# A graph-attention and LSTM kernel on one core: the prologue's loads, statistics and bias work reordered

## The diff under test

All of x is loaded ahead of the other large loads on SyncE's queue; the LSTM's weights, which ACT's queue loaded beside x, follow x on SyncE's queue, ahead of the adjacency. DVE takes the statistics of one group ahead, two blocks after each of the first four norms of a group, in place of a whole group at a time, and its loop over norms is written out. The scaling of weights stands after groups 4, 5 and 6; the small tables and zero fills stand at the start. The waits for t and s, their loads back, and the bias work with its row sums move from the first block into the second, so that the end of the first block waits for none of them.

```diff
+                sp.dma_start(wih[:, :, :], w_ih_t.rearrange("(k p) g -> p k g", p=P)).then_inc(row_loaded, 16)
+                sp.dma_start(whh[:, :, :], w_hh_t.rearrange("(k p) g -> p k g", p=P)).then_inc(row_loaded, 16)
+                sp.dma_start(fb[:, 0, :], fw.to_broadcast([P, D])).then_inc(row_loaded, 16)
+                sp.dma_start(fb[:, 1, :], bw.to_broadcast([P, D])).then_inc(row_loaded, 16)
+                sp.dma_start(BL, b_lin.rearrange("(o g) -> o g", o=1).to_broadcast([P, 2])).then_inc(row_loaded, 16)
+                sp.dma_start(wl[:, :, :], w_lin_t.rearrange("(k p) g -> p k g", p=P)).then_inc(row_loaded, 16)
+                sp.dma_start(gates[:, :], b_ih.rearrange("(o g) -> o g", o=1).to_broadcast([P, G4])).then_inc(bias_loaded, 16)
+                sp.dma_start(xp[:, :], b_hh.rearrange("(o g) -> o g", o=1).to_broadcast([P, G4])).then_inc(bias_loaded, 16)
...
-                                 t_line[q * COLS:(q + 1) * COLS].rearrange("(o n) -> o n", o=1).to_broadcast([R, COLS])
-                                 ).then_inc(t_loaded, 16)
-                s_ig = s_line.rearrange("(g i l) -> i g l", g=SETS, l=L)
-                for q in range(SETS):
-                    sp.dma_start(s_perm[q * R:(q + 1) * R, :, 0:WARM], s_ig[:, :, OFF:L]).then_inc(line_loaded, 16)
-                    sp.dma_start(s_perm[q * R:(q + 1) * R, :, WARM:L], s_ig[:, :, 0:OFF]).then_inc(line_loaded, 16)
-                sp.wait_ge(t_loaded, 16 * SETS)
-                sp.wait_ge(line_loaded, 32 * SETS)
-
             @block.scalar
             def _(act):
                 act.dma_start(w_sb[:, :, 0:D], w_gnn.rearrange("(k p) d -> p k d", p=P)).then_inc(w_loaded, 16)
...
-                act.dma_start(wih[:, :, :], w_ih_t.rearrange("(k p) g -> p k g", p=P)).then_inc(row_loaded, 16)
-                act.dma_start(whh[:, :, :], w_hh_t.rearrange("(k p) g -> p k g", p=P)).then_inc(row_loaded, 16)
-                act.dma_start(gates[:, :], b_ih.rearrange("(o g) -> o g", o=1).to_broadcast([P, G4])).then_inc(row_loaded, 16)
-                act.dma_start(xp[:, :], b_hh.rearrange("(o g) -> o g", o=1).to_broadcast([P, G4])).then_inc(row_loaded, 16)
-                act.dma_start(fb[:, 0, :], fw.to_broadcast([P, D])).then_inc(row_loaded, 16)
-                act.dma_start(fb[:, 1, :], bw.to_broadcast([P, D])).then_inc(row_loaded, 16)
-                act.dma_start(BL, b_lin.rearrange("(o g) -> o g", o=1).to_broadcast([P, 2])).then_inc(row_loaded, 16)
-                act.dma_start(wl[:, :, :], w_lin_t.rearrange("(k p) g -> p k g", p=P)).then_inc(row_loaded, 16)
...
-                rstd(0)
-                rstd(1)
-                for g in range(XL):
-                    if g + 2 < XL:
-                        rstd(g + 2)
-
-                    with pool.Fori(g * XB, (g + 1) * XB) as b:
+                def add(lo, hi):
+
+                    with pool.Fori(lo, hi) as b:
                         pool.wait_ge(wh_ready, b + 1)
                         hold(pool)
                         pool.wait_ge(part_ready, b + 1)
@@ -285,23 +269,52 @@
                         nc.gpsimd.tensor_tensor(part_sum, part_sum, wh[:, bass.ds(b, 1), 0:D].rearrange("p o d -> p (o d)"),
                                                 ALU.add).then_inc(part_ready, 1)
 
+                rstd(0)
+                for g in range(XL):
+                    add(max(0, g * XB - 6), g * XB + 2)
+                    if g + 1 < XL:
+                        rstd(g + 1)
+                add(L - 6, L)
+
...
-                def stats(g):
-
-                    blocks = range(g * XB, (g + 1) * XB)
-                    dve.wait_ge(x_loaded[g], 16 * SETS)
-                    for b in blocks:
-                        nc.vector.bn_stats(stat_all[:, 6 * b:6 * b + 6], x_all[:, b, 0:D]).then_inc(st_done, 1)
-                    for b in blocks:
-                        dve.wait_ge(st_done, b + 1)
-                        nc.vector.bn_aggr(mv_all[:, 2 * b:2 * b + 2], stat_all[:, 6 * b:6 * b + 6]).then_inc(ag_done, 1)
...
+                dve.wait_ge(consts, 8)
+                v.tensor_reduce(out=band[:, 0:R], in_=ident[:, :].rearrange("p (q i) -> p i q", q=SETS), axis=AX.X, op=ALU.add)
+                v.tensor_reduce(out=spread_of[:, :, 0], in_=ident[:, :].rearrange("p (q i) -> p q i", q=SETS), axis=AX.X,
+                                op=ALU.add).then_inc(table_step, 1)
+                v.memset(hT[:, :, :], 0.0)
+                v.memset(c2[:, :], 0.0)
+                v.memset(S2[:, :, :], 0.0)
...
+                def stat_at(b):
+
+                    v.bn_stats(stat_all[:, 6 * b:6 * b + 6], x_all[:, b, 0:D]).then_inc(st_done, 1)
+
+                def mean_at(b):
+
+                    dve.wait_ge(st_done, b + 1)
+                    v.bn_aggr(mv_all[:, 2 * b:2 * b + 2], stat_all[:, 6 * b:6 * b + 6]).then_inc(ag_done, 1)
...
                     dve.wait_ge(ag_done, (g + 1) * XB)
-                    nc.vector.tensor_scalar(rstd_all[:, g * XB:(g + 1) * XB],
-                                            mv_all.rearrange("p (b c) -> p b c", c=2)[:, g * XB:(g + 1) * XB, 1],
-                                            EPS, None, ALU.add).then_inc(rs_in, 1)
-
-                stats(0)
+                    v.tensor_scalar(rstd_all[:, g * XB:(g + 1) * XB],
+                                    mv_all.rearrange("p (b c) -> p b c", c=2)[:, g * XB:(g + 1) * XB, 1],
+                                    EPS, None, ALU.add).then_inc(rs_in, 1)
...
-                def norm_ahead(b, u):
-
-                    dve.wait_ge(hnT_mm, b + 1)
-                    hold(dve)
-                    norm(b + 2, u)
+                def next_norm(b, u):
+
+                    dve.wait_ge(hnT_mm, b - 1)
+                    norm(b, u)
 
                 dve.wait_ge(rs_done, 1)
                 norm(0, 0)
                 norm(1, 1)
-                stats(1)
                 for g in range(XL):
-                    if g + 2 < XL:
-                        stats(g + 2)
+                    first = max(2, g * XB)
+                    if g > 0:
+                        dve.wait_ge(rs_done, g + 1)
                     if g + 1 < XL:
-                        dve.wait_ge(rs_done, g + 2)
-                    with dve.Fori(g * XB // 2, ((g + 1) * XB - (2 if g == XL - 1 else 0)) // 2) as i:
-                        for u in range(2):
-                            norm_ahead(2 * i + u, u)
+
+                        dve.wait_ge(x_loaded[g + 1], 16 * SETS)
+                    for b in range(first, first + 4):
+                        next_norm(b, b % 2)
+                        if g + 1 < XL:
+                            ahead = (g + 1) * XB + 2 * (b - first)
+                            stat_at(ahead)
+                            stat_at(ahead + 1)
+                            mean_at(ahead)
+                            mean_at(ahead + 1)
+                    if g + 1 < XL:
+                        variances(g + 1)
+                    for b in range(first + 4, (g + 1) * XB):
+                        next_norm(b, b % 2)
+
+                    if g == 4:
+                        dve.wait_ge(row_loaded, 6 * 16)
+                    if g in (4, 5):
+                        t, scale = ((wih, 1.0), (whh, 0.5))[g - 4]
+                        for lo, hi, f in ((0, 2 * D, 0.5), (2 * D, 3 * D, 1.0), (3 * D, G4, 0.5)):
+                            if scale * f != 1.0:
+                                v.tensor_scalar(t[:, :, lo:hi], t[:, :, lo:hi], scale * f, None, ALU.mult)
+                    if g == 6:
+                        v.tensor_scalar(wl[:, :, :], wl[:, :, :], 0.5, None, ALU.mult)
+                        v.tensor_scalar(fb[:, :, :], fb[:, :, :], 0.5, None, ALU.mult)
 
                 dve.wait_ge(stT_mm, 1)
                 nc.vector.tensor_copy(st_out[0:L, :, :], ps_h[0:L, 0:2 * P].rearrange("p (a b) -> p a b", a=2)).then_inc(stT_ready, 1)
-
-                dve.wait_ge(row_loaded, 8 * 16)
-                for t, scale in ((wih, 1.0), (whh, 0.5)):
-                    for lo, hi, f in ((0, 2 * D, 0.5), (2 * D, 3 * D, 1.0), (3 * D, G4, 0.5)):
-                        if scale * f != 1.0:
-                            nc.vector.tensor_scalar(t[:, :, lo:hi], t[:, :, lo:hi], scale * f, None, ALU.mult).then_inc(wih_scaled, 1)
-                nc.vector.tensor_scalar(wl[:, :, :], wl[:, :, :], 0.5, None, ALU.mult)
-                nc.vector.tensor_scalar(fb[:, :, :], fb[:, :, :], 0.5, None, ALU.mult)
-                v = nc.vector
...
-                def follow(ins, k):
-                    ins.then_inc(bias_step, 1)
-                    dve.wait_ge(bias_step, k)
-
-                follow(v.tensor_tensor(gates[:, :], gates[:, :], xp[:, :], ALU.add), 1)
-                v.tensor_scalar(gates[:, 0:2 * D], gates[:, 0:2 * D], 0.5, None, ALU.mult)
-                follow(v.tensor_scalar(gates[:, 3 * D:G4], gates[:, 3 * D:G4], 0.5, None, ALU.mult), 2)
-
-
-                dve.wait_ge(row_sum_mm, 1)
```

(99 more changed lines are left out.)

## The computation

```python
x = x + gnn(layernorm(x), adj, W, a)      # x 8192 x 256, adj 8192 x 8192, f32
x = x + ffn(layernorm(x)[None], W_ih, W_hh, b_ih, b_hh, W_lin, b_lin, fw, bw)[0]
def gnn(h, adj, W, a):
    Wh = h @ W                            # 8192 x 256
    e = leaky_relu(Wh @ a[:256] + (Wh @ a[256:]).T, 0.2)
    attention = softmax(where(adj > 0, e, -9e15), axis=1)
    return elu(attention @ Wh)
def ffn(...):                             # LSTM over the rows, then logits, argmax,
    gates = x @ W_ih.T + b_ih + b_hh + h @ W_hh.T          # prefix and suffix sums
```

## The kernel as it stood

| | us |
|---|---|
| time, median of 3 runs (lowest, highest) | 2731.78 (2729.64, 2733.15) |
| the profiled execution's own time | 2733.56 |
| its span in the profile | 2731.9 |
| PE busy in the span | 2583.7 (95%) |
| DVE busy | 2386.6 (87%) |
| ACT busy | 2099.2 (77%) |
| POOL busy | 312.6 (11%) |

### Its profile

One profiled execution on the slowest core, in us unless ns is written; L12 is line 12 of the kernel. 1 busy time (PEld: TensorE's weight loads), 2 busy tenths in 40 slices (PEclk: granted clock), 3 DMA queues, 4 the chain that ended last, 5 costly groups with the idle time before them and its releaser, 6 DMA issues. The chain is left out here.

```text
span 2731.9 us, 40450 instructions
## 1 busy us (share of the span) xinstructions
PE 2583.7 (95%) x10904; PEld 1992.2 (73%) x10904; DVE 2386.6 (87%) x3616; ACT 2099.2 (77%) x3171; POOL 312.6 (11%) x474
## 2 busy tenths in 40 slices
PE   4769999999999999999999999999999999996994
PEld 3557777777777777777777777777777777773662
DVE  4589999999999999999999999999999999973886
ACT  2478888888888888888888888888888888862331
POOL 3400000000000000000021111111111111121000
PEclk9989999999999999999999999999999999998996
DMA  9145555555565555555555556555555665521444
GB/s 255 42 95 144 135 137 137 137 137 137 140 146 138 146 146 146 146 139 134 133 134 134 148 142 150 144 134 133 134 135 145 147 150 141 132 87 52 138 129 148
DMA packets 106915, 370.58 MB, mean 136 GB/s; under 512 B 24448, under 2 KB 57728, under 8 KB 73984
## 3 DMA queue, kind: packets, MB, share of 16 engines
q1 hardware_dynamic: 91104, 320.09, 48.8%
q0 software_dynamic: 13824, 46.15, 4.4%
q10 hardware_dynamic: 1952, 3.94, 0.5%
HBM read 315.49 MB, written 54.59 MB: 135 GB/s over the span
## 5 line engine op out<-in xcount | busy, mean ns | idle before, releaser
L934 PE MATMUL ps_o<-wh,turnd 128*128 128x257 f32 x8192 | 1848.1, 381 | 16.1 <-DVE turnd L776 16.0
L934 PEld LDWEIGHTS ps_o<-wh,turnd 128*128 128x128 f32 x8192 | 1535.5, 190 | 288.8 <-issue 47.6
L637 ACT ACTIVATE ex<-raw,small 128x512 f32<-128x512 f32 x1024 | 679.1, 712 | 166.4 <-DVE small L762 166.4
L641 ACT ACTIVATE raw<-raw,small 128x512 f32<-128x512 f32 x1024 | 678.1, 711 | 0.0
L739 DVE CUSTOM_DVE_ANT_0 raw<-t_sb,raw 128x2048 f32<-128x2048 f32 x256 | 583.7, 2281 | 94.8 <-ACT raw L627 88.1
L769 DVE TENSOR_TENSOR raw<-ex,raw 128x1024 f32<-128x1024 f32 x512 | 612.6, 1211 | 33.7 <-ACT raw L641 30.2
L627 ACT ACTIVATE raw<-raw,small 128x2048 f32<-128x2048 f32 x256 | 504.9, 1997 | 174.7 <-DMA raw<-adj 161.5
L776 DVE STREAM_TRANSPOSE turnd<-raw 128x2048 f32<-128x2048 f32 x256 | 590.1, 2305 | 2.9 <-PE ps_o L934 0.2
L955 PE MATMUL ps_g<-wih,xnT 128*128 128x512 f32 x512 | 232.5, 597 | 0.6 <-ACT xnT L652 0.6
L964 PE MATMUL ps_g<-whh,hT 128*128 128x512 f32 x512 | 230.2, 592 | 1.2 <-ACT xp L659 1.2
L955 PEld LDWEIGHTS ps_g<-wih,xnT 128*128 128x128 f32 x512 | 97.6, 191 | 98.2 <-issue 93.1
(11 more groups left out here) (182 smaller groups left out, 1769.1 us busy)
## 6 DMA issues: line engine op xcount, KB each, us to landing
raw<-adj SPq DMA_DIRECT2D x1024, 256.0 KB, 8.9
xp_dram<-xp POOLq DMA_DIRECT2D x64, 512.0 KB, 2.9
raw<-xp_dram SPq DMA_DIRECT2D x32, 512.0 KB, 3.4
wh<-x SPq DMA_DIRECT2D x32, 256.0 KB, 11.2
x_in<-x SPq DMA_DIRECT2D x64, 128.0 KB, 6.9
x_dram<-x POOLq DMA_DIRECT2D x64, 128.0 KB, 2.5
out<-wh SPq DMA_DIRECT2D x8, 1024.0 KB, 7.8
base_dram<-base POOLq DMA_DIRECT2D x32, 128.0 KB, 4.5
```

Of the source, the lines that this page charges most:

```text
L637: nc.scalar.activation(ex[:, h, g % 2, :], raw[:, u, g, c * W:(c + 1) * W], ACT.Exp, bias=BOUND1[u][:, g:g + 1], scale=1.0)
L641: last = nc.scalar.activation(piece, piece, ACT.Exp, bias=BOUND2[u][:, g:g + 1], scale=SLOPE)
L934: last = nc.tensor.matmul(ps_o[u][:, 0:D + 1], turnd[:, c % 2, b * P:(b + 1) * P], wh[:, c * BQ + b, 0:D + 1], start=c == 0 and b == 0, st ...
```

## Timing with the edit

New time over old: 0.9897, so faster.

The kernel after takes 2702.64 us (median of 4 runs, 2700.83 to 2703.77); the kernel before took 2731.23 us in the 4 runs set against it, and the ratio on record is 0.9897, with a 95% interval of 0.9885 to 0.991. In the 13 runs of the kernel before that belong to the experiments it took 2731.25 us (2728.63 to 2734.03), and this is "before" from here on: 28.6 us less by the medians. The two profiled executions are 31.9 us apart (2733.56 and 2701.71 us).

The account below looks back on a forecast made before the run. The prologue was taken as a chain of its own, ahead of 64 tiles bound by TensorE. 23 us up to the transposed columns plus 5 us to the first guard gave 2731.8 - 28 = 2704 us, range 2694 to 2716.

Parts of the forecast that it names:

- the prologue is a chain whose gain shifts the rest as a whole: Prologue: nothing of the second block begins before t is back, so its gain or loss shifts the 64 tiles behind.
- TensorE keeps 1.13 us a block where nothing stops it: Prologue, up to the transposed columns: two blocks take 2.26 us undisturbed, so the 62 blocks left need 70 us.
- the 16 us by which its last 62 blocks exceeded that pace before: Prologue before: the blocks took 86.0 us against 70; the missing 16 us are gaps for the next group's statistics.
- about 5 us of gaps and weight scaling: Prologue after the change: 5 us of remaining gaps and weight scaling, added to the 70 us of blocks.
- a norm with two blocks of statistics at 1.4 us of VectorE: Prologue: estimated 1.4 us of VectorE against 1.13 us of TensorE; the two buffers should swallow most of it.
- TensorE's first block would come at about 19 us: Start of the prologue: first block put at about 19 us, where before it came at 20.92 us.
- a first pair of blocks: Start of the prologue, behind TensorE's first block: 2 us of slow start were allowed.
- their forecast: End of the prologue's first part: columns transposed at about 98 us, 23 us earlier than before.
- the second block's first guard would come 9.5 us behind the columns: Columns to guard, waiting for t alone: 3.6 us to issue, 1.7 issuing, 4.5 to landing; 14.6 us before.
- The sum: Whole kernel: both parts together gain 28 us, so 2731.8 - 28 = 2704 us.
- 23 + 5: Gains: 23 us up to the transposed columns, 5 us from there to the second block's first guard.
- The feared way to a slower kernel: Tiles' loop: another phase with its adjacency loads loses half a us per tile, 32 us, about 2736 us; slower: 0.02.

## Review

### Why the prediction was right or wrong

The kernel took 2702.64 us where 2704 us was forecast, and it was faster as forecast. The main cause of the 28.6 us is the schedule of the statistics on VectorE: with whole groups put back, two groups ahead, GpSimd's order of work with them, and all else of the change kept, the kernel took 14.7 us more (2717.30 us) and TensorE's gaps at the group edges were back. With the LSTM's weights alone loaded beside x again it took 4.7 us more (2707.36 us), though the prologue's products ended 9.7 us later; with the waits for s and t and the bias work alone back in the first block, 3.6 us more (2706.27 us). These three are 23.0 of the 28.6 us. With the first two taken back together it took 23.9 us more (2726.57 us), 4.7 us less than the kernel before: that holds the move into the second block and what was never taken back by itself, the written-out loop over norms, the early tables and the spread scaling, with which the prologue's products still ended 3.8 us earlier than before.

Point by point:

- That the prologue is a chain whose gain shifts the rest as a whole: it held. The first attention product starts 32.2 us earlier, the profiled span is 31.8 us shorter.
- That TensorE keeps 1.13 us a block where nothing stops it, and lost time to whole groups of statistics: it held. Its seven waits for VectorE in the prologue, 41.2 us, became one of 16.9 us.
- That the 16 us by which its last 62 blocks exceeded that pace before were all gaps of the statistics: they were so only in part. The five gaps make 9.3 us. Three blocks behind the first long wait took 2.6 us over the pace (35.14 to 41.12 us), three behind the gap that ended at 70.83 us another 1.6 us, and the end of the last block some 1.8 us, which the change can't take away.
- That about 5 us of gaps and weight scaling would remain: this step failed. I priced a norm with two blocks of statistics at 1.4 us of VectorE, and they took less, so that hardly any gap remained: from the third block to the last TensorE took 70.0 us (19.86 to 89.91 us) for 61 blocks, 1.1 us over its pace, and waited for VectorE not once. The timeline of VectorE in the kernel after:

```profile
26.76 0.38 DVE L328 TENSOR_SCALAR raw<-wh,raw 128x256 f32<-128x256 f32 x1
27.06 0.74 DVE L297 BATCH_NORM_STATS2 raw<-wh 128x6 f32<-128x256 f32 x2
27.72 0.30 DVE L302 BATCH_NORM_AGGREGATE raw<-raw 128x2 f32<-128x6 f32 x2
27.94 0.38 DVE L328 TENSOR_SCALAR raw<-wh,raw 128x256 f32<-128x256 f32 x1
```

  One turn is 27.94 - 26.76 = 1.18 us, 0.05 us over TensorE's 1.13; four of them in a row cost 0.2 us, and the two buffers held that. Each line starts 0.08 us before the one ahead of it has ended (26.76 + 0.38 = 27.14 against 27.06 us). The Trainium skill, page "VectorE: DVE Perf Modes", section "Two Vector instructions with no wait between them", says that a held Vector instruction starts only when every earlier one has finished. By these starts the instructions here were not held.
- That TensorE's first block would come at about 19 us: it came at 16.85 us, since x's first group was there at 10.9 us and not at 14.9 us. With the weights put back beside x it was there at 15.3 us. VectorE's first statistics, in the kernel before and in the kernel after:

```profile
14.92 2.71 DVE L295 BATCH_NORM_STATS2 raw<-wh 128x6 f32<-128x256 f32 x8 [14.92 <-DMA wh<-x]
```

```profile
10.86 2.71 DVE L313 BATCH_NORM_STATS2 raw<-wh 128x6 f32<-128x256 f32 x8 [6.79 <-DMA wh<-x]
```

  The start, 2.2 us, and the gaps, 3.9 us, less a first pair of blocks that took 3.0 us and not 2, are nearly all of the 5.2 us by which the transposed columns s and t beat their forecast (92.8 against 98 us).
- That the second block's first guard would come 9.5 us behind the columns (the terms added to 9.8): it came 10.7 us behind them. The loads of t landed 3.3 to 5.6 us after issue, 4.5 in the middle; the guard needs the last, and I had taken the middle one. The profile puts the guard's last wait of 1.10 us down to ScalarE's mask, but the five masks began 7.8 us before the guard at some 2 us each, so the first was long there. With the weights alone put back beside x the same wait, 2.47 us, is put down to the load of t.
- The sum: the traces give 28.3 us up to the columns and 3.9 us from there to the guard, 32.2 us, where I had 23 + 5. The medians give 28.6 us, because the profiled execution of before was near the top of its runs (2733.56 us, runs from 2728.63 to 2734.03 us) and that of after was under its median. So the time hit closer than the terms did, by luck.
- The feared way to a slower kernel, another phase of the tiles' loop against its loads, did not come: from the first product to the end it took 2572.0 us before and 2572.4 us after.

Open: with the weights alone put back beside x the second block's products began 9.4 us later but the time grew by 4.7 us only; why its tiles gained time was not found.

### What to carry to other kernels

Where an engine feeds a pipeline two buffers deep and also prepares later groups, put the preparation between the feeds in pieces that stay within what the buffers hold: here two blocks of statistics behind a norm cost TensorE almost nothing, and eight at once stopped it at every group. Load first what the first stage reads; a queue beside it takes its share of the DMA engines at once, and here x came at half its pace while the weights moved. Let the end of a block wait only for what the next block needs first, and let the one instruction that needs the rest wait for it.

### What the runs showed of the hardware

The DMA engines' busy share says little of the bytes. Two views of DMA up to 35 us, 40 slices each; the first of the kernel after, in which from 9.5 us on only x moves (5395 of 5396 packets up to 35 us, at 204 GB/s):

```profile
DMA  0059999999999999999999999999999999999999
GB/s 0 0 169 288 302 204 193 234 219 197 217 205 192 224 201 190 225 200 187 227 198 193 213 199 192 221 195 203 220 191 203 214 198 204 219 191 205 214 191 210
```

and of the kernel with the weights alone put back beside x:

```profile
DMA  0059999999999999999999999999999999999999
GB/s 0 0 173 266 293 207 199 208 235 329 312 321 331 316 343 343 344 323 324 313 317 323 289 284 212 191 203 210 193 217 213 201 211 203 195 217 201 201 218 201
```

Both show 9 tenths busy, at about 205 GB/s for x alone and up to 344 GB/s with the weights. But x lost by it: with the weights its second group came 25.91 - 15.31 = 10.6 us behind the first, where with x alone, in the kernel with only the statistics taken by whole groups again, two more groups came in 21.36 - 11.04 = 10.3 us. The Trainium skill, page "DMA: Bandwidth & Descriptors", section "Queues, rings and completion order", says that each DMA engine goes round the queues that have work, a packet at a time. That x came at half its pace while the second queue had work agrees with it.

Behind a short stop of TensorE its clock fell in some places and not in others. In the kernel before five gaps of 1.86 us looked alike, but behind the one that ended at 70.83 us the granted clock was 0.50 from 72 to 74 us, its lower level of 1.2 GHz:

```profile
72.00:73.00 1.00, 1.00 (x5) 0.71 (x4) 0.54 (x1) 0.00 (x0) 0.39 (x1) 0.50 0.34 115
73.00:74.00 1.00, 1.00 (x5) 0.81 (x4) 0.30 (x1) 0.71 (x3) 0.20 (x1) 0.50 0.02 8
```

The columns are the stretch, its length, busy us and instructions of PE, PEld, DVE, ACT and POOL, TensorE's granted clock, DMA share and GB/s. The three blocks from 70.83 us on took 5.0 us, where behind the gap that ended at 83.55 us they took 3.3 us. With only the statistics taken by whole groups again the same came once, behind the last gap, of 2.43 us (0.50 from 80 to 82 us), and with the weights back beside x as well, once more behind the last (0.50 from 90 to 92 us). In the kernel after, without gaps, it did not come until the products were done. What tells one gap from the other was not tried, and that the stop brings the fall is not shown beyond this.
